# Reordered norms at a batch change, and router logits turned by VectorE, in an attention and FFN kernel

### What does this kernel compute?

```python
x_norm = (x - mu) / jnp.sqrt(var + EPS) * gamma + beta
q, k, v = x_norm @ qkv[:, :KEY], x_norm @ qkv[:, KEY:2*KEY], x_norm @ qkv[:, 2*KEY:]
attn = softmax(where(causal, q @ k.T * scale, -inf))
x = layernorm(x + (attn @ v @ o_proj + x))
route_probs = softmax(x @ wr.T)                  # 8 experts
routes_k, indices_k = top_k(route_probs, 2)
gates = routes_k / sum(routes_k)
h = silu(silu(x @ w1.T) @ w3.T) @ w2.T
out = zeros_like(x)
for k in range(2):
    out = out.at[indices_k[:, k]].add(gates[:, k:k+1] * h)
x = layernorm(x + out)
```

### What was edited?

At the batch change, input pair 1 of the next batch (`norm_x(b + 1, 1)`) is normalised in tile 14 in the place of `norm_behind(13)`. The latter moves into tile 15, and `norm_behind(14)` comes behind it. TensorE transposes input units 2 and 3 one step later in tile 15. Unit 1 of key group 1 is transposed into another PSUM bank. In the last batch the last split of w1 and w3 moves from tile 14 to tile 15.

In the FFN, VectorE's copy of the logits and TensorE's four transposes are replaced by four 32x32-block transposes of VectorE, each from PSUM partitions 0 to 31 into one quarter of the partitions. The wait for the fold constant moves from the head of the FFN to its end. TensorE runs 12 products without use before the last gate product, and 8 behind it.

```diff
--- before.py
+++ after.py
@@ -146,6 +146,11 @@
         TURN0 = 4
         ATTN = 6
         XBANK = 7
+        SPARE = 2
+
+        def x_bank(g, u):
+            return SPARE if g == 1 and u == 1 else XBANK
+
 
 
         consts_memset = sem("consts_memset")
@@ -210,6 +215,7 @@
         WARMING = 14
 
         XUNITS = 4
+        QUADRANTS, LANES = 4, 32
 
         def turn_bank(n):
             return TURN0 + n % 2
@@ -256,7 +262,7 @@
         h1_hi = sb("h1_hi", [P, DC, GROUP * P], F32R, stage2)
         h1_lo = sb("h1_lo", [P, DC, GROUP * P], F32R, stage2)
         act_f = sb("act_f", [P, 2, D], F32, stage2)
-        logits_t = sb("logits_t", [P, GROUP * P], F32, stage2)
+        logits_t = sb("logits_t", [P, GROUP, LANES], F32, stage2)
         fold_rows = sb("fold_rows", [P, P], F32, stage2)
         expert_f = sb("expert_f", [P, GROUP, E], F32, stage2)
         euler = sb("euler", [P, GROUP, E], F32, stage2)
@@ -287,7 +293,7 @@
         rrstd = sb("rrstd", [E, 1], F32, stage2)
 
         LOGIT = 4
-        LOGIT_T = 5
+        IDLE_BANK = 5
         ACC = 7
         FINAL = 6
 
@@ -315,7 +321,6 @@
         h2_ready = sem("h2_ready")
         logits_product = sem("logits_product")
         logits_copied = sem("logits_copied")
-        logits_turned = sem("logits_turned")
         logits_shifted = sem("logits_shifted")
         exp_ready = sem("exp_ready")
         gates_ready = sem("gates_ready")
@@ -347,7 +352,6 @@
             pe.matmul(o, w_lo, ms, start=False, stop=False, skip_group_check=True)
             return pe.matmul(o, ws, m_lo_, start=False, stop=last, skip_group_check=True)
 
-        QUADRANTS, LANES = 4, 32
         LOADS = QUADRANTS * DMA
 
         def load_x1(engine, slot, first_row):
@@ -531,16 +535,18 @@
                     norm_x(b, 2 * (g + 2))
                 if k == 3 and g + 2 == GROUPS and not last:
                     norm_x(b + 1, 0)
-                if t:
+                if t == TILES - 2 and not last:
+                    norm_x(b + 1, 1)
+                if t == TILES - 1:
+                    norm_behind(b, t - 2)
+                if t and t != TILES - 2:
                     norm_behind(b, t - 1, z=2 if before or t > 1 else 1)
-                elif before:
+                elif t == 0 and before:
                     norm_behind(b - 1, TILES - 1)
                 if t == TILES - 1 and not last:
                     norm_x(b + 1, 2)
                 if k == 0 and g + 1 < GROUPS:
                     norm_x(b, 2 * (g + 1) + 1)
-                if t == TILES - 2 and not last:
-                    norm_x(b + 1, 1)
 
             def batch(b, last):
                 for t in range(PEELED, TILES):
@@ -614,7 +620,7 @@
                 act.wait_ge(x_turned, b * (GROUPS * XUNITS) + n + 1)
                 for k in range(2):
                     c = 2 * (u % 2) + k
-                    last = act.activation(affine[:, 256 * k:256 * (k + 1)], psum[:, XBANK, 256 * k:256 * (k + 1)],
+                    last = act.activation(affine[:, 256 * k:256 * (k + 1)], psum[:, x_bank(g, u), 256 * k:256 * (k + 1)],
                                           ACT.Identity, bias=beta_sb[:, c:c + 1], scale=gamma_sb[:, c:c + 1])
                 last.then_inc(affine_ready, 1)
                 if u % 2 == 1 and more:
@@ -716,6 +722,10 @@
                     turn_x(b + 1, 0, 0)
                 if t == TILES - 1 and not last:
                     turn_x(b + 1, 0, 2)
+                if t == TILES - 1 and last:
+                    split_w13(2 * (GROUP - 1))
+                if t == TILES - 1:
+                    norm_behind(b, t - 2)
                 if more and k == 1:
                     norm_x(b, 2 * (g + 1) + 1)
                 for c in range(max(chunks(t), n_next)):
@@ -741,7 +751,7 @@
                     norm_x(b, 2 * (g + 2))
                 if k == 3 and g + 2 == GROUPS and not last:
                     norm_x(b + 1, 0)
-                if t and not (t == TILES - 1 and not last):
+                if t and t != TILES - 2 and not (t == TILES - 1 and not last):
                     norm_behind(b, t - 1, (0, 1) if before or t > 1 else (0,))
                 if t == TILES - 2 and not last:
                     norm_x(b + 1, 1)
@@ -758,7 +768,7 @@
                     norm_behind(b - 1, TILES - 1)
 
                 from_tile = TILES - 1 - GROUP
-                if last and from_tile <= t < TILES - 1:
+                if last and from_tile <= t < TILES - 2:
                     split_w13(2 * (t - from_tile))
                 if last and from_tile - 1 <= t < TILES - 2:
                     if t >= from_tile:
@@ -997,6 +1007,12 @@
                 if t == TILES - 2 and not last:
                     split_x(b + 1, 0, 0)
                 if t == TILES - 1 and not last:
+                    split_x(b + 1, 0, 1)
+                if t == TILES - 1 and last:
+                    split_w13(2 * (GROUP - 1))
+                if t == TILES - 1:
+                    norm_behind(b, t - 2)
+                if t == TILES - 1 and not last:
                     split_x(b + 1, 0, 2)
                 if t in FAR:
                     for c in range(2, chunks(t)):
@@ -1006,16 +1022,18 @@
                     norm_x(b, 2 * (g + 2))
                 if k == 3 and g + 2 == GROUPS and not last:
                     norm_x(b + 1, 0)
-                if t:
+                if t == TILES - 2 and not last:
+                    norm_x(b + 1, 1)
+                if t and t < TILES - 2:
                     norm_behind(b, t - 1, z=2 if before or t > 1 else 1)
-                elif before:
+                elif t == 0 and before:
                     norm_behind(b - 1, TILES - 1)
                 if t + 1 < GROUP:
                     split_v(b, t + 1)
-                if t == TILES - 2 and not last:
-                    split_x(b + 1, 0, 1)
                 if t == TILES - 1 and not last:
                     split_x(b + 1, 0, 3)
+                if t == TILES - 1:
+                    norm_behind(b, t - 1)
                 if t == TILES - 1 and last:
                     dve.wait_ge(x1_loaded[0], LOADS)
                     turn_x1(0, 0)
@@ -1108,7 +1124,7 @@
 
             dve.wait_ge(iota_ready, 1)
 
-            ROUTE = 15
+            ROUTE = 14
 
             def group(i, last, parity, loads):
                 count = [0]
@@ -1134,15 +1150,15 @@
                     dve.tensor_tensor(h1_lo[:, n, :], act_f[:, n % 2, :], h1_hi[:, n, :], ALU.subtract).then_inc(h1_ready, 1)
 
                 dve.wait_ge(logits_product, i + 1)
-                dve.tensor_copy(logits_t[:], psum[:, LOGIT, :]).then_inc(logits_copied, 1)
-                split_h1(0)
-
-                dve.wait_ge(logits_turned, i + 1)
-                halves = psum[:, LOGIT_T, :].rearrange("p (t e) -> p t e", e=P)
-                mine(dve.tensor_copy(logits[:], halves[:, :, 0:E]))
-                mine(dve.tensor_tensor(logits[:], logits[:], halves[:, :, E:2 * E], ALU.add))
+                rows_of = psum[0:LANES, LOGIT, :].rearrange("e (t q i) -> e t q i", q=QUADRANTS, i=LANES)
+                for q in range(QUADRANTS):
+                    turned_ = dve.transpose(logits_t[q * LANES:(q + 1) * LANES, :, :], rows_of[:, :, q, :])
+                turned_.then_inc(logits_copied, 1)
+                dve.wait_ge(logits_copied, 1 + i + 1)
+                mine(dve.tensor_tensor(logits[:], logits_t[:, :, 0:E], logits_t[:, :, E:2 * E], ALU.add))
                 mine(dve.tensor_reduce(lmax[:], logits[:], AX.X, ALU.max))
                 dve.tensor_tensor(shifted[:], logits[:], spread(lmax[:]), ALU.subtract).then_inc(logits_shifted, 1)
+                split_h1(0)
                 if not last:
                     dve.wait_ge(x1_loaded[1 - parity], loads)
                     dve.wait_ge(x1t_ready, i * DC + DC)
@@ -1234,12 +1250,13 @@
                 n = g * XUNITS + u
                 if u % 2 == 0:
                     pe.wait_ge(x_normed, b * (TILES // 2) + n // 2 + 1)
-                pe.wait_ge(affine_ready, 1 + b * (GROUPS * XUNITS) + n)
+                if x_bank(g, u) == XBANK:
+                    pe.wait_ge(affine_ready, 1 + b * (GROUPS * XUNITS) + n)
                 for k in range(2):
                     c = 2 * (u % 2) + k
                     for tile in range(2):
                         at = 256 * k + P * tile
-                        last = pe.transpose(psum[:, XBANK, at:at + P], xin[:, tile, c * P:(c + 1) * P], ident[:])
+                        last = pe.transpose(psum[:, x_bank(g, u), at:at + P], xin[:, tile, c * P:(c + 1) * P], ident[:])
                 last.then_inc(x_turned, 1)
 
             def project_g(b, g, first=False):
@@ -1343,11 +1360,11 @@
                     turn_x(b, g + 1, 2)
                 if t == TILES - 2 and not last:
                     turn_x(b + 1, 0, 0)
-                if t == TILES - 1 and not last:
-                    turn_x(b + 1, 0, 2)
                 if t + 1 < GROUP:
                     project_v(b, t + 1)
```

(21 more changed lines are left out.)

### Where does the old version spend its time?

One profiled execution on the slowest core, in us unless ns is written; L12 is line 12 of the kernel. 1 busy time (PEld: TensorE's weight loads), 2 busy tenths in 40 slices (PEclk: granted clock), 3 DMA queues, 4 the chain that ended last, 5 costly groups with the idle time before them and its releaser, 6 DMA issues.

```text
span 1660.5 us, 23631 instructions
## 1 busy us (share of the span) xinstructions
PE 1626.9 (98%) x7615; PEld 1344.8 (81%) x7615; DVE 879.6 (53%) x2264; ACT 681.2 (41%) x1301; POOL 284.5 (17%) x491
## 2 busy tenths in 40 slices
PE   9999999899999989999999999999989999999998
PEld 7888888788888878888887788888878888888886
DVE  5464645455364554556455455555555655556553
ACT  5443433353343344343333335333344444454443
POOL 1121101121120112121110112020131212212121
PEclk9999999999999999999999999999999999999999
DMA  4111625321153431124534122253663313133100
GB/s 159 58 64 53 156 78 137 86 93 54 59 139 96 118 105 64 64 89 106 131 88 115 51 83 102 77 137 95 156 135 56 51 25 51 28 48 48 27 0 8
DMA packets 365766, 136.64 MB, mean 82 GB/s; under 512 B 317008, under 2 KB 321104, under 8 KB 365664
## 3 DMA queue, kind: packets, MB, share of 16 engines
q1 hardware_dynamic: 354768, 116.48, 28.2%
q10 hardware_dynamic: 10896, 18.90, 3.4%
HBM read 79.73 MB, written 55.59 MB: 81 GB/s over the span
## 4 chain that ended last, share of the span: by engine, by line
PE 55%; issue 33%; POOL 5%; ACT 3%; DVE 2%; DMA 1%; SPq 0%; POOLq 0%; ACTq 0%; DVEq 0%
PE psum L346 17%; PE psum L348 16%; PE psum L347 16%; POOL rstd L507 2%; ACT tok L633 1%; PE psum L1306 1%; ACT xin L633 1%; PE psum L1242 1%; PE psum L1422 1%; PE psum L1421 1%; PE psum L1414 1%; PE psum L1413 1%; POOL expo L582 1%; POOL shift L509 1%; DVE stats L884 1%
## 5 line engine op out<-in xcount | busy, mean ns | idle before, releaser
L346 PE MATMUL psum<-xt_hi,g_hi 128*128 128x512 f32 (+3 forms) x640 | 237.4, 371 | 0.4 <-DVE g_lo L910 0.4
L348 PE MATMUL psum<-xt_lo,g_hi 128*128 128x512 f32 (+3 forms) x640 | 229.6, 359 | 0.0
L347 PE MATMUL psum<-xt_hi,g_lo 128*128 128x512 f32 (+3 forms) x640 | 229.2, 358 | 0.0
L346 PE MATMUL psum<-v_hi,pt_hi 128*128 128x512 f32 x544 | 222.9, 410 | 4.9 <-DVE tok L952 3.2
L347 PE MATMUL psum<-v_hi,pt_lo 128*128 128x512 f32 x544 | 215.2, 396 | 0.0
L348 PE MATMUL psum<-v_lo,pt_hi 128*128 128x512 f32 x544 | 215.1, 395 | 0.0
L504 POOL TENSOR_TENSOR var_eps<-meanvar,eps 128x2 f32<-128x2 f32 (+1 forms) x97 | 19.3, 199 | 1025.9 <-DVE meanvar L888 1023.6
L933 DVE TENSOR_REDUCE rowmax<-psum 128x1 f32<-128x512 f32 (+3 forms) x160 | 97.0, 607 | 149.1 <-PE psum L348 147.8
L808 ACT ACTIVATE act_f<-psum 128x512 f32<-128x512 f32 x128 | 76.6, 598 | 209.7 <-PE psum L348 209.7
L633 ACT ACTIVATE tok<-tok,shift,rstd 128x512 f32<-128x512 f32 x128 | 97.4, 808 | 99.7 <-POOL shift L509 99.4
L582 POOL TENSOR_TENSOR expo<-euler,shifted 128x32 f32<-128x32 f32 x16 | 86.9, 5432 | 297.8 <-DVE shifted L1145 297.8
(11 more groups left out here) (150 smaller groups left out, 3410.5 us busy)
## 6 DMA issues: line engine op xcount, KB each, us to landing
xin<-in_x ACTq DMA_DIRECT2D x64, 256.0 KB, 2.8
tok<-in_x SPq DMA_DIRECT2D x64, 256.0 KB, 2.7
x_scratch<-tok SPq DMA_DIRECT2D x64, 256.0 KB, 2.2
out_dram<-tok SPq DMA_DIRECT2D x64, 256.0 KB, 2.3
p_scratch<-probs SPq DMA_DIRECT2D x64, 256.0 KB, 2.0
probs<-p_scratch SPq DMA_DIRECT2D x256, 64.0 KB, 2.6
x_in<-x_scratch SPq DMA_DIRECT2D x64, 256.0 KB, 4.1
p_scratch<-probs SPq DMA_DIRECT2D x16, 192.0 KB, 1.9
```

Source lines behind the costliest of these rows:

```text
L346: pe.matmul(o, ws, ms, start=first, stop=False, skip_group_check=True)
L347: pe.matmul(o, w_lo, ms, start=False, stop=False, skip_group_check=True)
L348: return pe.matmul(o, ws, m_lo_, start=False, stop=last, skip_group_check=True)
```

### How long did it take before?

| what | value |
|---|---|
| time, median of 3 | 1663.91 us (1661.66 to 1664.42) |
| the profiled execution: its time, its span | 1662.27 us, 1660.5 us |
| TensorE (PE) busy | 1626.9 us, 98% |
| VectorE (DVE), ScalarE (ACT), GpSimd (POOL) busy | 879.6, 681.2, 284.5 us |
| granted TensorE clock at 301 to 313 us, before the first batch change | 1.00 |
| the same at 317 to 322 us, and at 1214.7 to 1219.5 us in the last batch | 0.66 and 0.64 |
| the last product of the kernel (L1475), 8 passes of 512 columns | 3.62 us |

### Did it help?

| | before | changed |
|---|---|---|
| time, median | 1662.86 us (1661.66 to 1664.42) | 1645.21 us (1644.69 to 1647.08) |
| span of the profiled execution | 1660.5 us | 1643.0 us |
| TensorE busy | 1626.9 us | 1616.7 us |

The account below looks back on a forecast made before the run. TensorE, busy 98% of the span, was taken as the bound. Minus 15.6 (batch changes), plus 6.9 (last batch with fold constant), minus 7.2 (FFN), plus 1.1 (end): about minus 15, so 1649 us, range 1641 to 1656.

Parts of the forecast that it names:

- a saving that doesn't exist: At the kernel's end, the final product's eight passes were to save 1.6 us.
- The batch changes: At three batch changes, TensorE's 4.2 us stops shrink to some 0.5 us: minus 5.2 us each, minus 15.6 in all.
- the FFN: In 16 FFN groups, TensorE loses the four transposes: minus 0.45 us each, minus 7.2 us.
- the last batch: In tile 15, VectorE waits for later FFN loads, delaying attention: plus 8.2 us, less 1.3 for the fold constant.
- the end: Around the last gate product, passes outlast their waits, less the final product's saving: plus 1.1 us.
- The fold constant's wait: Counted with the last batch, the fold constant gives back 1.3 us.
- the low clock behind the wait: Behind each batch-change stop, a slow stretch at granted clock 0.66 costs about 1.4 us more.
- the order of the norms: At batch changes, the second input pair ahead of tile 13's normalisation leaves some 0.5 us of idle.
- The third attention chunk: In the last batch, this chunk, at 1223.08 before, was to start near 1229.7.
- the low clock behind it: In the last batch, behind the late third attention chunk: about 1.6 us at the low clock.
- The 24 passes of filling: Before the last gate product, 128-column passes of 0.126 us each outlast the wait by 1.4 us.
- the 16 behind it: Behind the last gate product, 128-column passes of 0.126 us each outlast the wait by 1.3 us.

### Why was the prediction right, and which of its terms were off?

The forecast was 1649 us, 15 us faster, by a sum of four terms. Measured were 1645.2 us, 17.65 us faster. All four terms were of the right sign; the largest was too small, and the last rested in part on a saving that doesn't exist. The batch changes and the FFN gave 2.2 and 1.1 us more than forecast, the last batch and the end lost 0.3 and 1.0 us more; that these partly cancel is luck.

**What made the kernel faster.** TensorE is 98% busy, so only its own stops and instructions count. Its three stops at the batch changes (4.2 us each, followed by a stretch at a granted clock of 0.66, 0.50 and 0.50) went to 0.4 us (for the attention bank that the residual frees) at a clock of 1.00, and gave 5.2, 6.2 and 6.4 us, 17.8 in all. The four transposes in each FFN group left TensorE, 8.3 us in 16 groups. The fold constant's wait, no longer at the FFN's head, gave 1.4 us by the two traces; it wasn't tried alone. Against that stand 8.6 us lost in the last batch, and 2.1 us at the end. That makes 16.8 us; 0.6 us more separate the two traces ahead of the first batch change, and are scatter.

**The batch changes, forecast at 15.6 us.** (5.2 us each; 4.2 less 0.5 and 1.4 more, the figures it names, make 5.1.) The mechanism was right: the second input pair's statistics and scaling stood behind those of tile 13, ahead of where TensorE wanted the inputs; 0.4 us of idle was left where 0.5 was forecast. The size was off because the low clock behind the wait was priced from the first change alone, 1.4 us, while at the second and third, where the granted clock was 0.50 and not 0.66, it cost about 2.4 and 2.6 us (6.2 and 6.4 less the 3.8 us of idle saved). It isn't the place that decides: in the kernel with the logits' turn alone, which keeps the stops of 4.2 us, the clock over the 5 us from the end of each was 0.50, 0.69 and 0.66, the lowest at the first. The forecast also put the gain down to the order of the norms. With the norms alone reordered the kernel took 1648.5 us, and with TensorE's transposes alone moved a chunk later 1647.4 us, both against 1663.0 us. Either breaks the long wait and keeps the clock at 1.00; what is left at each change is 1.0 us for the scaled inputs plus 0.5 us for the PSUM bank of the transposes in the first, and 1.2 to 1.3 us for the residual behind the statistics in the second. Together they leave 0.4 us. The Trainium skill, "TensorE: Matmul & The Clock Gate", "Wait — 56ns, not 53.3ns?", gives 426.7 ns as the spacing of 512-column products on the slow clock, 215.7 on the fast one; the trace agrees in the first, 0.43 us at a granted clock of 0.50, and shows 0.23 us at 1.00.

**The last batch, forecast to lose 8.2 us, with 1.3 us given back by the fold constant's wait.** It lost 8.6, and 1.4 came back. The third attention chunk began 6.3 us late against the lead gained so far (forecast 6.6), and the low clock behind it cost 2.2 us (forecast 1.6). The chain was as forecast: the norm of tile 13, moved into tile 15, holds back the store of that tile, SyncE issues the first FFN loads behind that store, and VectorE waits for the loads ahead of a low part that attention's third chunk needs; TensorE stood for 10.9 us. With the old order of norms and w1/w3 splits put back in the last batch alone the kernel took 1636.2 us, 26.8 us under its own measurement of before, and the loads started 7.2 us earlier. Of norm and split, which went back together, the split takes 1.2 us of VectorE; their shares weren't measured apart. With VectorE making the low parts ahead of its wait for the loads, and the loads as late, it took 1641.0 us, and TensorE waited 5.2 us at the FFN's head instead. So both the late loads and VectorE's order carry the loss; the change would be worth about 9 us more if it kept the old order in the last batch.

**The FFN, forecast at 7.2 us.** With the logits' turn by VectorE alone the kernel took 1653.8 us against 1663.0 us, and TensorE's way through the FFN was 8.1 us shorter, 0.51 us a group; the forecast counted 0.45 us, only the steps next to the transposes. VectorE's four turns (0.31 us each) and the sums behind them brought no wait of TensorE. The Trainium skill, "VectorE: DVE Perf Modes", "The three transpose paths", has VectorE's transpose as one of 32x32 blocks only. That is all the logits need: their 16 used rows lie in one block of 32, as the four 32x128 instructions of this trace show.

**The end, forecast to lose 1.1 us.** It lost 2.1. The 24 passes of filling delay the last gate product by 1.0 us, where 1.4 was forecast (they took 2.60 us, 0.11 each, and not 0.126), and the 16 behind it the rest by 1.1, where 1.3 was. The step that failed was the saving against these: the forecast took the final product's eight passes, 0.43 us apart, as slowed by the clock, and credited 1.6 us for speeding them up. They take 0.43 us at a granted clock of 1.00, in the kernel before and after, 3.62 us both times. This product is of plain float32 operands, those of 0.23 us are of float32r; the passes of both have 512 columns. But the filling isn't without effect: without it the changed kernel took 1645.0 us, no less than with it, as the clock then fell over the two last products (0.73), and they took 1.7 us longer. The same happened in the kernel whose only change was the logits' turn (0.74). In the kernel before it didn't, with waits as long, nor in the two whose only changes were at the batch changes. So the three kernels that stayed at 1.00 without filling turn the logits on TensorE, and the two that fell turn them on VectorE. That is a pattern of one trace each, and its cause stays open.

### What carries over to other kernels?

A wait of the engine that bounds the kernel costs more than its length where the clock falls behind it: price the wake at every occurrence, not at the first, and give it a range, as it differed between equal stops. When work is moved later to clear a wait in a loop, follow it separately through the last pass, where other work hangs on its end: here a store that moved with it held back loads, and cost half as much as the three loop passes gained. A spacing reads as a low clock only beside the granted clock of that stretch and an instruction of the same operand type.

### What did the runs show of the hardware?

- Stops of 4.2 us at the batch changes were followed by a granted clock of 0.50 to 0.69 over 5 us in two kernels, stops of 1.0 to 1.3 us in the same places by 1.00. The stop of 3.2 us in the last batch was followed by 0.66 to 0.67 over 5 us in all five kernels that have it. Stops of 0.7 to 1.5 us at the kernel's end were followed by 1.00 in three kernels and by about 0.74 in two.
- A pass of 512 columns was spaced at 0.43 us for plain float32 operands and at 0.23 us for float32r, both at a granted clock of 1.00; at 0.50 the first was spaced at 0.86 us, the second at 0.43.
- One VectorE transpose can read a PSUM block in partitions 0 to 31 and write it into another quarter of SBUF's partitions: 32x128 elements took 0.31 us (median of 64).
